# Metaformer block on one core: GpSimd sums the squares of the convolution, its other sums move to PSUM, the late half of x comes in eight loads

## The chip, the cores and the metric

The kernel runs on one core of a Trainium2 chip. The metric is the device time of one execution in microseconds (us), the median of three runs. The engines of a core work side by side, each on its own queue, and wait for one another by semaphores: TensorE (PE, matmuls), VectorE (DVE), ScalarE (ACT), GpSimd (POOL), and SyncE (SP), which here only issues DMAs. The compute memories are SBUF and, for the results of matmuls, PSUM. All data are float32.

## The reference

x has the shape (4, 64, 256, 64): batch, channels, T, F. What is computed, cut to its core:

```python
# first mixer: LayerNorm over channels, depthwise 7x7 convolution, LayerNorm over channels, MLP
n = (x - mean_c(x)) / sqrt(var_c(x) + 1e-6)
y = depthwise_conv7x7(n, dw_w) + dw_b
y = (y - mean_c(y)) * rsqrt(var_c(y) + 1e-5) * ln_g + ln_b
x = x + (gelu(y @ w1.T + b1) @ w2.T + b2) * ls
# second mixer: tokens of 64 channels, LayerNorm, projection with batch norm, recurrence over tokens
t = tokens(x)
w = batchnorm((layernorm(t)) @ W.T) * gamma + beta
for each token: state = sigmoid(w[token] + state @ V.T)
out = t + states
```

The four batches are worked in two halves of two batches. Each of the three normalisations needs sums over the 64 channels, which in this kernel lie side by side along the free dimension during the convolution.

## The kernel before, in words

All of x lies in one SBUF tile, `field`: 128 partitions (16 columns of F by 8 rows of T), and for each half m and channel c a slot pair of 264 columns (`BOTH`: two batches, 4 by 33). `arena` is a second SBUF tile that the stages share by offsets.

Loading and statistics of x. SP loads the first half in eight pieces (`x_first_in`), then four taps, then two pieces of 16 channels of the second half (`x_in`, `LATE_LOAD`); ACT issues the other two pieces in the middle of its work on the first group of channels (L377 to 378). ACT squares x in chunks of four channels (`square_x`, L641, 1056 columns); DVE adds the squares up (`sum_x2`, L852). The sums of x itself are made by PE for some channels, with matmuls against the identity into PSUM (`add_x`, L1257: the first 56 channels of the first half, the first 16 of the second), and by DVE for the rest (`sum_x`, L827, `sum_x_rest`). DVE makes the variance, ACT its root (`root`, L649), DVE the reciprocal (`inverse`, L873). Then DVE normalises x in place, eight channels at a time, in two instructions (`norm_x`, L877: less the mean, times the inverse, 2112 columns each).

Convolution. For each channel PE multiplies two shifted views of the slot by tap matrices of 192 KB, which SP loads into a ring of four, and adds a third matmul over a halo tile (`conv`, L1273). POOL issues four halo copies from SBUF to SBUF for each turn of four channels (`load_halo`, L572), into a ring of three turns, when DVE has normalised those channels and PE is done with the slot of three turns ago. The results alternate between four PSUM banks (`CONV_RING`); ACT empties a bank in two instructions (`keep_ring`, L654): y with its bias back into `field`, its square into `square2` in `arena`, two groups of eight channels deep.

Sums of y. DVE adds y up in `conv_acc` or `y_acc` (SBUF) and the squares in `square_total` (PSUM, the columns of `bank_tw`), in adds of four channels by 256 columns (`sum_conv`, L893, `sum_first_conv`, L923), and folds them (`total`, `conv_variance`). ACT takes the root of the variance (root 2 for the first half, root 3 for the second), DVE the reciprocal. ACT may not write a group of squares before DVE has added the group two before it (`conv_summed`). The order of DVE's work is written out by hand (L961 to 1036).

Weights. DVE scales w1 and W (`scale_weights`, L942); between the two halves of the convolution PE makes their means by matmuls into `bank_y` (L1301 to 1307) and DVE takes them off (`centre_weights`, L953, in the middle of the second half). The main stage waits for that (`consts`, 4).

After the convolution: `slots` runs 64 blocks of four rows through scaling (`scale_y`, L1023), transposes, the two matmuls of the MLP, the statistics of tokens and the projection. PE starts the first block (`turn_y(0, 0)`, L1391) before the last four channels of the convolution. Then comes the recurrence in four chains of steps, while POOL adds its states to the tokens (`add_states`, L352) and SP stores the output.

Of the kernel before, what the change touches and what calls it, by code (L numbers as in the profile page):

```python
# [16 lines left out]
H = C  # L17
# [35 lines left out]
ON_TENSOR = (C - LOAD, C // 4)  # L53
# [52 lines left out]
def build(nc, xa, x_blocks, taps, dw_b, ln_g, ln_b, w1t, b1, w2t, b2, ls, wt, vt, gamma, beta, out):  # L106
    ctx = ExitStack()
    with ctx:
# [19 lines left out]
        sums_at = 31 * BLOCK  # L128
        arena = sb("arena", [P, sums_at + 6 * COLS])
# [17 lines left out]
        y_acc = arena[:, x_chunk_at:x_chunk_at + QUAD * 2 * ROWS2].rearrange("p (c n) -> p c n", c=QUAD)  # L147
        conv_acc_at = square2_at + 2 * GROUP * 2 * ROWS2 + RAW_COLS
        conv_acc = arena[:, conv_acc_at:conv_acc_at + QUAD * 2 * ROWS2].rearrange("p (c n) -> p c n", c=QUAD)
        square_acc_at = conv_acc_at + SQUARES * BOTH  # L150
        square_acc = arena[:, square_acc_at:square_acc_at + SQUARES * BOTH].rearrange("p (c q) -> p c q", c=SQUARES)
        assert square_acc_at + SQUARES * BOTH <= 30 * BLOCK
# [37 lines left out]
        sum1, sum2, sum1_b = (arena[:, at:at + BOTH] for at in range(sums_at, sums_at + 3 * BOTH, BOTH))  # L190
# [6 lines left out]
        bn_parts = sb("bn_parts", [P, BLOCKS, nc.vector.BN_STATS_DIM])  # L197
        bn = sb("bn", [P, 8])
        sums = arena[:, 30 * BLOCK:31 * BLOCK].rearrange("p (i n) -> p i n", i=2)
        sum2_b_at = x_chunk_at + SQUARES * BOTH  # L200
        assert sum2_b_at + BOTH <= square2_at
        sum2_b = arena[:, sum2_b_at:sum2_b_at + BOTH]
        means, inverses = (sum1, sum1_b), (sum2, sum2_b)
# [26 lines left out]
        bank_o = pb("bank_o", 512)  # L230
        x_sum = [bank[:, 0:BOTH] for bank in (bank_o, bank_y)]
# [9 lines left out]
        x_in = [sem(f"x_in{k}") for k in range(C // LATE_LOAD)]  # L241
# [3 lines left out]
        x_summed, squared1, square_summed = sem("x_summed"), sem("squared1"), sem("square_summed")  # L245
        var_ready, std_ready = sem("var_ready"), sem("std_ready")
        normed1 = sem("normed1")
        conv_done, conv_kept, conv_summed = sem("conv_done"), sem("conv_kept"), sem("conv_summed")
        conv_added = sem("conv_added")
# [114 lines left out]
        def by_row(ap):  # L364
            return ap.rearrange("p (x t) -> p x t", t=BT)

# [173 lines left out]
        def _(pool):  # L540
# [41 lines left out]
            for k in range(5):  # L582
                load_halo(0, k * TAP_RING, k)
            with rolled(pool, 5 * TAP_RING, 14 * TAP_RING, CONV_TURN) as i:
                for k in range(5, 5 + HALO_RING):
                    load_halo(0, i + (k - 5) * TAP_RING, k)
            for k in range(14, 16):
                load_halo(0, k * TAP_RING, k)
            with rolled(pool, 0, 15 * TAP_RING, CONV_TURN) as i:
                for k in range(16, 16 + HALO_RING):  # L590
                    load_halo(1, i + (k - 16) * TAP_RING, k)
            load_halo(1, 15 * TAP_RING, 31)
# [47 lines left out]
        def _(act):  # L640
            def square_x(n):  # L641

                m, piece = divmod(n, PIECES)
                act.wait_ge(x_in[piece // (PIECES // 4)] if m else x_first_in[piece // 2], 16)
# [41 lines left out]
            root(0, inverses[0])  # L686
            act.wait_ge(bias_in, 16)
            for n in range(PIECES, EARLY_SQUARES):
                square_x(n)

# [833 lines left out]
```

## Time and profile before

The runs took 757.81, 759.61 and 759.91 us, the median 759.61. The profiled execution took 757.03 us; its span from the first to the last instruction is 755.1 us, at a mean granted PE clock of 0.963.

| | |
|---|---|
| PE busy | 677.5 us, 90% |
| DVE busy | 620.8 us, 82% |
| ACT busy | 490.6 us, 65% |
| POOL busy | 274.5 us, 36% |
| convolution (L1284, L1286) | 142.8 and 79.7 us of PE in 512 and 256 matmul records |
| taps (192 KB each) | 2.9 us from issue to landing, median of 128 |
| halo copies (73.5 KB each) | 3.2 us from issue to landing, median of 128 |
| late half of x, issued by ACT (2112 KB each) | 12.6 us from issue to landing, median of 2 |
| scaling of 264 columns by a number (L968) | 0.30 us |
| subtraction of 256 columns, all in SBUF (L937) | 0.42 us |
| reciprocal of 264 columns (L875) | 1.80 us |

A float32 matmul leaves two records in the trace. Busy time is an average over stages; which engine sets the end of a stage is read from the chain of waits and from the table by stage. The last stage, where SP stores the output, begins near 675 us.

### The profile page before, as it was taken

What the parts mean: (1) busy time and instruction counts of PE and PEld (TensorE: products, weight loads), DVE (VectorE), ACT (ScalarE), POOL (GpSimd) and SP (SyncE); (2) the same over time, 40 slices, a digit from 0 to 9 for tenths busy, and PEclk for the clock granted to TensorE, in tenths of its full rate; (3) what the DMA queues carried; (4) which work ended last, traced back from release to release, by engine and by line L of the source; (5) the groups of instructions that cost most, each with busy time, mean ns of one, the idle gap of its engine ahead of it and who ended that gap; (6) DMA issues with size and microseconds to landing.
All of it is one profiled execution on the core that took longest, in us unless ns stands there. A gap on an engine that the chain in (4) does not pass through costs nothing.

```text
span 755.1 us, 13012 instructions
## 1 busy us (share of the span) xinstructions
PE 677.5 (90%) x2939; PEld 395.8 (52%) x2939; DVE 620.8 (82%) x1037; ACT 490.6 (65%) x851; POOL 274.5 (36%) x259
## 2 busy tenths in 40 slices
PE   6974999779996899999999899999999997799992
PEld 5863887568885634444444344443344443466661
DVE  5894599999999587888888788886888878788887
ACT  6532777435663587777777577775777774587882
POOL 1651343135342003223223223222232235019995
PEclk9986999979998999999999999999999999899997
DMA  9958777557775313444444444434444445649995
GB/s 372 369 131 280 193 193 183 140 122 193 201 198 132 108 29 98 127 127 149 134 140 143 112 133 146 140 127 126 135 145 140 134 146 181 256 161 339 419 404 202
DMA packets 76366, 136.08 MB, mean 180 GB/s; under 512 B 14736, under 2 KB 49104, under 8 KB 74784
## 3 DMA queue, kind: packets, MB, share of 16 engines
q1 hardware_dynamic: 69152, 121.26, 49.1%
q0 software_dynamic: 6880, 10.01, 5.9%
q10 hardware_dynamic: 288, 4.33, 1.7%
q8 instruction: 13, 0.21, 0.1%
q14 instruction: 33, 0.27, 0.1%
HBM read 92.08 MB, written 33.80 MB: 167 GB/s over the span
## 4 chain that ended last, share of the span: by engine, by line
PE 64%; DVE 26%; issue 4%; DMA 3%; ACT 2%; DVEq 0%; POOL 0%; ACTq 0%; SPq 0%; POOLq 0%
PE bank_h L1334 15%; PE bank_o L1366 15%; PE bank_h L1417 9%; PE bank_tw L1359 8%; DVE arena L825 8%; PE bank_h L1284 4%; DVE bank_tw L825 4%; DVE field L884 4%; PE bank_o L1260 4%; PE bank_y L1324 4%; PE bank_tw L1316 3%; DVE field L885 3%; DMA arena<-in_taps 2%; PE bank_h L1286 2%; DVE bank_h L1181 1%
## 5 line engine op out<-in xcount | busy, mean ns | idle before, releaser
L600 POOL TENSOR_TENSOR arena<-t_var,half 128x8 f32<-128x8 f32 x64 | 105.8, 1652 | 292.4 <-DVE t_var L1045 292.4
L1284 PE MATMUL bank_h<-field,arena 128*128 (+1 forms) x512 | 142.8, 403 | 33.6 <-DMA arena<-in_taps 14.4
L726 ACT ACTIVATE arena<-bank_h,b_all 128x1024 f32<-128x1024 f32 x128 | 136.5, 1131 | 0.0
L1284 PEld LDWEIGHTS bank_h<-field,arena 128*128 128x128 f32 x512 | 100.4, 201 | 57.1 <-issue 35.7
L1334 PE MATMUL bank_h<-y_t,w_c 64*128 64x512 f32 x512 | 128.7, 621 | 1.4 <-ACT arena L726 1.4
L1366 PE MATMUL bank_o<-arena,w_s 128*64 128x512 f32 x512 | 124.0, 605 | 0.3 <-DVE arena L1109 0.3
L378 POOL DMA_DIRECT2D arena<-field x128 | 78.6, 619 | 123.3 <-PE bank_h L1286 102.5
L660 ACT ACTIVATE field<-bank_h,dwb 128x256 f32 (+1 forms) x128 | 60.9, 476 | 82.8 <-PE bank_h L1286 82.5
L1181 DVE SCALAR_TENSOR_TENSOR bank_h<-field,bn,bank_h 128x256 f32<-128x256 f32 (+1 forms) x188 | 76.4, 459 | 13.9 <-PE bank_h L1417 12.1
L1109 DVE SCALAR_TENSOR_TENSOR arena<-bank_o,cols,arena 128x512 f32<-128x512 f32 x64 | 48.1, 751 | 39.3 <-PE bank_o L1366 38.4
L1286 PE MATMUL bank_h<-arena 96*128 96x256 f32 x256 | 79.7, 393 | 0.0
L356 POOL TENSOR_TENSOR arena<-arena,field 128x1024 f32<-128x1024 f32 x30 | 69.5, 2370 | 25.9 <-ACT field L781 25.9
L745 ACT ACTIVATE bank_tw<-bank_tw 128x512 f32<-128x512 f32 x62 | 36.1, 582 | 62.7 <-DVE t_sum L1061 62.6
L1366 PEld LDWEIGHTS bank_o<-arena,w_s 128*64 128x64 f32 x512 | 31.2, 136 | 84.9 <-issue 84.9
L1029 DVE TENSOR_TENSOR arena<-field 128x512 f32 (+1 forms) x64 | 68.5, 1070 | 4.4 <-PE bank_y L1324 4.3
L1359 PE MATMUL bank_tw<-arena,w_diag 128*128 128x512 f32 x118 | 66.3, 644 | 5.0 <-DVE arena L1074 4.7
L1334 PEld LDWEIGHTS bank_h<-y_t,w_c 64*128 64x128 f32 x512 | 44.5, 188 | 43.5 <-issue 43.3
L1417 PE MATMUL bank_h<-field,v_diag 128*128 (+1 forms) x248 | 62.3, 395 | 3.8 <-ACT field L781 2.6
L781 ACT ACTIVATE field<-bank_h,bn 128x256 f32 (+1 forms) x128 | 55.4, 475 | 13.5 <-DVE bank_h L1181 12.9
L739 ACT ACTIVATE arena<-arena 128x512 f32<-128x512 f32 x63 | 39.8, 631 | 34.0 <-DVE arena L1109 33.8
L663 ACT ACTIVATE arena<-bank_h,dwb 128x256 f32 (+1 forms) x128 | 60.2, 471 | 0.0
L1286 PEld LDWEIGHTS bank_h<-arena 96*128 96x128 f32 x256 | 51.2, 200 | 7.8
(138 smaller groups left out, 939.1 us busy)
## 6 DMA issues: line engine op xcount, KB each, us to landing
arena<-in_taps SPq DMA_DIRECT2D x128, 192.0 KB, 2.9
arena<-in_x_blocks SPq DMA_DIRECT2D x64, 256.0 KB, 2.7
t_dram<-arena SPq DMA_DIRECT2D x64, 256.0 KB, 2.9
arena<-t_dram SPq DMA_DIRECT2D x32, 512.0 KB, 6.2
out<-arena SPq DMA_DIRECT2D x32, 512.0 KB, 5.4
arena<-r_dram SPq DMA_DIRECT2D x120, 128.0 KB, 2.9
arena<-field POOLq DMA_DIRECT2D x128, 73.5 KB, 3.2
field<-in_xa SPq DMA_DIRECT2D x8, 1056.0 KB, 12.0
```

Source lines behind the costliest of these rows:

```text
L356: return eng.tensor_tensor(at, at, by_strip[:, strip], ALU.add)
L378: return eng.dma_start(halo[to:to + HALO_F * R_IN, k, :, to_at:to_at + HALO_RUN], slots_of[source:source + HALO_F * R_IN, m, bass.ds(2 * i ...
L600: pool.tensor_tensor(r, t_var[:, (k - 5) % 4, :].rearrange("p (t g) -> p t g", g=2), half[:].rearrange("p (t g) -> p t g", g=2), ALU.pow). ...
L726: nc.scalar.activation(hidden[:, kk % 2, q, :], bank_h[q][:], ACT.Gelu_apprx_tanh, bias=b1_all[:, q:q + 1]).then_inc(gelu_done, 1)
L825: return dve.tensor_tensor(out, a, b, ALU.add)
L1181: last = dve.scalar_tensor_tensor(to, wx, bn[:, 6:7], to, ALU.mult, ALU.add)
L1284: pe.matmul(conv_out[j], tap_ring[:, j, shift * P:(shift + 1) * P], strips[:, m, c, :, :, shift:shift + R_OUT], start=(shift == 0), stop=F ...
L1286: pe.matmul(conv_out[j], tap_ring[0:HALO, j, 2 * P:3 * P], halo_strips[:, group, j, :, :, 0:R_OUT], start=False, stop=True).then_inc(conv_ ...
L1334: last = pe.matmul(bank_h[q][:, g * BLOCK:(g + 1) * BLOCK], w1_c[gp, q * P:(q + 1) * P], y_t[gp, kk, :], start=True, stop=True)
L1359: pe.matmul(bank_w, w_diag[:], t_norm, start=True, stop=True).then_inc(wx_done, 1)
L1366: last = pe.matmul(bank_o[g * C:(g + 1) * C, :], w2_s[:, q, :], hidden[:, kk, q, g * BLOCK:(g + 1) * BLOCK], start=(q == 0), stop=(q == 1))
L1417: pe.matmul(pre[lane], v_diag[:], y, start=True, stop=True).then_inc(vy_done[lane], 1)
```

## The change

GpSimd (`add_squares`) adds the squares of the convolution into `square_total`, which moves from PSUM into `arena`. It does so three turns behind its halo copies, whose loops are now written out. The total of y moves from SBUF into PSUM (`y_total`, the columns of `bank_tw`), for both halves; `sum_conv` adds only y. The means of x (one for each half) and one inverse for both lie in PSUM, in the columns of the former `bank_o` and `bank_y`, which are now one tile `bank_oy`; `keep_mean` copies the mean there, `inverse` writes there. PE sums 24 instead of 16 channels of the second half of x, into a bank of the convolution, from which ACT copies the sum (`x_part`); the fourth channel of the convolution waits for that copy (`x_part_kept`). DVE's chunks of x begin at channel 24. ACT issues the late half of the second x in eight loads of four channels, one after each four channels that it keeps, instead of two of 16. The root of the second x stands between the two turns of ACT's seventh group instead of after it. PE's matmuls for the means of the weights stand behind 15 of the 16 turns of the second half, after the last normalisation, and DVE's `centre_weights` behind its seventh group of the second half. DVE's order is written anew.

```diff
-ON_TENSOR = (C - LOAD, C // 4)
+ON_TENSOR = (C - LOAD, 24)
...
-        square_total = bank_tw[:].rearrange("p (c n) -> p c n", c=QUAD)
-        bank_y = pb("bank_y", 512)
+        y_total = bank_tw[:].rearrange("p (c n) -> p c n", c=QUAD)
+        bank_oy = pb("bank_oy", 1024)
+        bank_o, bank_y = bank_oy[:, 0:512], bank_oy[:, 512:1024]
...
-        x_sum = [bank[:, 0:BOTH] for bank in (bank_o, bank_y)]
+        means = [bank_oy[:, at:at + BOTH] for at in (0, 2 * BOTH)]
+        x_sum = [means[0], bank_h[1][:, 512:512 + BOTH]]
+        inverse_x = bank_oy[:, BOTH:2 * BOTH]
+        w1_mean, wt_mean, b1_add = bank_y[:, 0:HID], bank_y[:, HID:HID + H], bank_o[:, 0:2]
...
+        def second_x(eng, c):
+
+            eng.wait_ge(x_in[c // LATE_LOAD] if c < HALF else x_late_in[(c - HALF) // SQUARES], 16)
...
+            def add_squares(turn):
+
+                group, quad = divmod(turn, GROUP // QUAD)
+                pool.wait_ge(conv_kept, (turn + 1) * QUAD)
+                kept = square2[:, group % 2, quad * QUAD:(quad + 1) * QUAD, :]
+                if group % GROUPS:
+                    pool.wait_ge(squares_added, turn)
+                    pool.tensor_tensor(square_total, square_total, kept, ALU.add).then_inc(squares_added, 1)
+                elif quad:
+                    if group:
+                        pool.wait_ge(squares_taken, 1)
+                    pool.tensor_tensor(square_total, square2[:, group % 2, 0:QUAD, :], kept, ALU.add).then_inc(
+                        squares_added, 2)
+
+            for turn in range(NP * C // TAP_RING + HALO_RING):
+                if turn < NP * C // TAP_RING:
+                    m, i = divmod(turn * TAP_RING, C)
+                    load_halo(m, i, turn)
+                if turn >= HALO_RING:
+                    add_squares(turn - HALO_RING)
...
                 if past(m * GROUPS + g, 2):
-                    act.wait_ge(conv_summed, g + (m * GROUPS - 1))
+                    act.wait_ge(squares_added, g * 2 + (m * GROUPS - 1) * 2)
...
-                        if (g, i) == (0, 0):
-                            for k in range(2, C // LATE_LOAD):
-                                load_x(act, 1, k * LATE_LOAD, LATE_LOAD, x_in[k])
+                        late = g * GROUP + i
+                        if late < HALF:
+                            load_x(act, 1, HALF + late, SQUARES, x_late_in[late // SQUARES])
...
+            act.wait_ge(x_summed, 2)
+            nc.scalar.activation(x_part, x_sum[1], ACT.Copy).then_inc(x_part_kept, 1)
...
-                keep_conv(0, g, g % 2)
                 if g == GROUPS - 2:
-                    root(1, inverses[1])
+                    act.wait_ge(squares_added, (g - 1) * 2)
+                    keep_ring(0, g, g % 2, 0)
+                    root(1, x_variance)
+                    keep_ring(0, g, g % 2, CONV_RING)
...
+            def inverse(n, to, ap):
                 dve.wait_ge(std_ready, n + 1)
-                link(dve.reciprocal(ap, ap))
+                link(dve.reciprocal(to, ap))
+
+            def keep_mean(m):
+                link(dve.tensor_scalar(means[m], x_mean, 1.0, None, ALU.mult))
...
+            def sum_conv(m, g, quads=(0, 1)):
+
+                acc = by_batch(y_total)
+                for quad in quads:
+                    dve.wait_ge(conv_kept, m * C + g * GROUP + (quad + 1) * QUAD)
+                    if g:
+                        link(add(acc, acc, conv_at(m, g, quad * QUAD)))
+                    elif quad:
+                        link(add(acc, conv_at(m, g, 0), conv_at(m, g, QUAD)))
...
-                    link(add(sum1_b, x_chunk[:, 0], x_chunk[:, 1]))
-                    dve.wait_ge(x_summed, 2)
-                    link(add(sum1_b, sum1_b, x_sum[1]))
+                    link(add(x_mean, x_chunk[:, 0], x_chunk[:, 1]))
+                    dve.wait_ge(x_part_kept, 1)
+                    link(add(x_mean, x_mean, x_part))
...
+            x_parts = (24, 32, 40, 52, C)
+            for j in range(3, GROUPS):
+                norm_x(0, j)
+                n = EARLY_SQUARES + 2 * (j - 3)
+                sum_x2(n)
+                sum_x2(n + 1)
+                if j > 3:
+                    sum_x(x_parts[j - 4], x_parts[j - 3])
+            sum_conv(0, 0)
+            sum_x2(NP * PIECES - 2)
+            sum_x2(NP * PIECES - 1)
+            variance(x_mean, x_variance, x_variance, EPS_CHANNEL, scratch1)
+            keep_mean(1)
+            sum_conv(0, 1)
+            inverse(1, inverse_x, x_variance)
+            for j in range(3):
+                norm_x(1, j)
+                sum_conv(0, j + 2)
...
+            dve.wait_ge(squares_added, 2 * GROUPS)
+            dve.tensor_reduce(sums[:, 1, :], square_total.rearrange("p c n -> p n c"), X, ALU.add).then_inc(squares_taken, 1)
...
             sum_conv(1, 5)
-            inverse(2, r_slots[:, 0])
             sum_conv(1, 6)
+            centre_weights()
...
+                    elif j == CONV_RING - 1:
+                        pe.wait_ge(x_part_kept, 1)
...
             pe.wait_ge(x_in[0], 16)
-            add_x(1, 0, ON_TENSOR[1], True, True)
+            add_x(1, 0, LATE_LOAD, True, False)
+            pe.wait_ge(x_in[1], 16)
+            add_x(1, LATE_LOAD, ON_TENSOR[1] - LATE_LOAD, False, True)
...
-            pe.wait_ge(weights_in, 16 * WEIGHT_DMAS)
-            pe.wait_ge(consts, 3)
-            pe.matmul(bank_y[:, 0:HID], same_g[:], w1_g, start=True, stop=True)
...
             with rolled(pe, 0, 15 * TAP_RING, CONV_TURN) as i:
                 for t in range(16, 16 + HALO_RING):
                     conv(1, i + (t - 16) * TAP_RING, t)
+
+            pe.wait_ge(normed1, NP * C)
+            pe.wait_ge(weights_in, 16 * WEIGHT_DMAS)
+            pe.wait_ge(consts, 3)
+            pe.matmul(w1_mean, same_g[:], w1_g, start=True, stop=True)
```

## Rows read from the trace of the kernel before

**Rows 1.** Table by stage: busy (count) by engine, PE clock, DMA share, GB/s
```profile
62.00:66.00 4.00, 2.93 (x6) 1.85 (x6) 0.00 (x0) 0.55 (x2) 0.00 (x0) 0.50 1.01 337
...
94.00:130.00 36.00, 34.84 (x156) 28.79 (x156) 34.83 (x23) 27.25 (x58) 14.74 (x24) 1.00 0.74 191
...
190.00:220.00 30.00, 29.20 (x133) 24.40 (x132) 29.04 (x21) 18.74 (x45) 12.29 (x20) 1.00 0.75 199
...
45.00:265.00 220.00, 188.04 (x796) 154.76 (x796) 187.90 (x145) 120.72 (x274) 74.03 (x121) 0.92 0.65 175
```

**Rows 2.** PE in order of time: start, us, [idle before]
```profile
33.10 7.39 PE L1260 MATMUL bank_y<-field,ident 128*128 128x264 f32 x32 [0.52 <-DMA field<-in_xa]
...
45.28 2.05 PE L1284 MATMUL bank_h<-field,arena 128*128 128x256 f32 x4 [4.79 <-DMA arena<-field]
...
78.58 1.03 PE L1284 MATMUL bank_h<-field,arena 128*128 x4
...
79.88 1.03 PE L1284 MATMUL bank_h<-field,arena 128*128 x4
```

**Rows 3.** Chain of waits, 250 to 300 us (start, us, what)
```profile
254.14 1.08 DVE arena L1029
...
255.35 0.63 PE bank_y L1324 x4
```

**Rows 4.** Waits (total, times, longest), 57 to 74, then 45 to 265
```profile
PE bank_h L1284 <- DMA arena<-in_taps: 10.2, 2, 5.5
...
PE bank_h L1284 <- ACT arena L663: 10.3, 2, 5.4
...
ACT field L652 <- DVE field L939: 9.2, 1, 9.2
...
PE bank_h L1284 <- DMA arena<-field: 8.7, 2, 4.8
```

**Rows 5.** Weight set-up in order of time, on PE and on DVE
```profile
155.90 0.60 PE L1303 MATMUL bank_y<-arena,same_g 128*128 128x256 f32 x2
...
156.59 0.60 PE L1306 MATMUL bank_o<-cols,arena 64*128 64x1 f32 x4
...
56.21 0.36 DVE L950 TENSOR_TENSOR same_h<-ident 128x64 f32<-128x64 f32 x2
...
178.86 0.45 DVE L957 TENSOR_TENSOR w_diag<-arena,bank_y 64x64 f32<-64x64 f32 x2
```

**Rows 6.** DVE's groups, 0 to 270 us: | busy, mean ns | idle before
```profile
L825 DVE TENSOR_TENSOR arena<-arena 128x1056 f32<-128x1056 f32 x30 | 37.7, 1258 | 7.4 <-ACT arena L646 6.5
...
L885 DVE TENSOR_TENSOR field<-field,arena 128x2112 f32<-128x2112 f32 x15 | 35.4, 2358 | 1.9 <-DVE field L884 0.5
...
L825 DVE TENSOR_TENSOR bank_tw<-bank_tw,arena 128x1024 f32<-128x1024 f32 x28 | 34.4, 1228 | 9.7 <-ACT arena L663 9.3
...
L825 DVE TENSOR_TENSOR arena<-arena,field 128x1024 f32<-128x1024 f32 x28 | 34.2, 1221 | 4.1 <-ACT arena L663 3.4
```

**Rows 7.** POOL's groups of the whole span
```profile
L378 POOL DMA_DIRECT2D arena<-field x128 | 78.6, 619 | 123.3 <-PE bank_h L1286 102.5 <-DVE field L885 19.9 <-issue 0.6
...
L356 POOL TENSOR_TENSOR arena<-arena,field 128x1024 f32<-128x1024 f32 x30 | 69.5, 2370 | 25.9 <-ACT field L781 25.9
```

**Rows 8.** DVE's groups, 655 to 676 (no POOL adds), 678 to 741 (with)
```profile
L1181 DVE SCALAR_TENSOR_TENSOR bank_h<-field,bn,bank_h 128x256 f32<-128x256 f32 x23 | 11.0, 484 | 0.8 <-PE bank_h L1417 0.8
...
L1181 DVE SCALAR_TENSOR_TENSOR bank_h<-field,bn,bank_h 128x256 f32<-128x256 f32 x119 | 53.0, 489 | 10.7 <-PE bank_h L1417 10.0 <-issue 0.3
```

**Rows 9.** POOL and DVE in order of time, 743 to 746 us
```profile
742.65 4.33 DVE L356 TENSOR_TENSOR arena<-arena,field 128x1024 f32<-128x1024 f32 x1 [0.83 <-ACT field L781]
...
743.55 2.36 POOL L356 TENSOR_TENSOR arena<-arena,field 128x1024 f32<-128x1024 f32 x1
```

**Rows 10.** DMA issues (KB, us to landing), 0 to 60, 57 to 70
```profile
field<-in_xa SPq DMA_DIRECT2D x2, 2112.0 KB, 25.7
...
arena<-in_taps SPq DMA_DIRECT2D x2, 192.0 KB, 10.9
```

More of the change, by code:

```diff
@@ L197, in build @@
         bn_parts = sb("bn_parts", [P, BLOCKS, nc.vector.BN_STATS_DIM])
+        x_part = bn_parts[:].rearrange("p a s -> p (a s)")[:, 0:BOTH]
         bn = sb("bn", [P, 8])
[L199 to L203, printed above, removed]
         scratch1 = square_acc[:, 0, :]
@@ L685, in _ @@
                 square_x(n)
-            root(0, inverses[0])
+            root(0, x_variance)
             act.wait_ge(bias_in, 16)
@@ L829, in sum_x @@
                 chunks = [flat(inner[:, 1, c:c + SQUARES]) for c in range(start, end, SQUARES)]
-                dve.wait_ge(x_in[(end - 1) // LATE_LOAD], 16)
+                for c in range(start, end, SQUARES):
+                    second_x(dve, c)
                 if start == ON_TENSOR[1]:
-                    dve.wait_ge(x_in[start // LATE_LOAD], 16)
                     link(add(x_chunk, chunks[0], chunks[1]))
@@ L881, in each @@
                 def each(s):
-                    return s[m].unsqueeze(1).to_broadcast([P, end - start, BOTH])
-                link(dve.tensor_tensor(at, at, each(means), ALU.subtract))
-                dve.tensor_tensor(at, at, each(inverses), ALU.mult).then_inc(normed1, end - start)
+                    return s.unsqueeze(1).to_broadcast([P, end - start, BOTH])
+                link(dve.tensor_tensor(at, at, each(means[m]), ALU.subtract))
+                dve.tensor_tensor(at, at, each(inverse_x), ALU.mult).then_inc(normed1, end - start)
             def by_batch(acc):
@@ L966, in _ @@
             dve.wait_ge(x_summed, 1)
-            link(add(sum1, sum1, x_sum[0]))
-            link(dve.tensor_scalar(sum1, sum1, 1.0 / C, None, ALU.mult))
-            variance(means[0], inverses[0], inverses[0], EPS_CHANNEL, scratch1)
-            inverse(0, inverses[0])
+            link(add(x_mean, x_mean, x_sum[0]))
+            link(dve.tensor_scalar(x_mean, x_mean, 1.0 / C, None, ALU.mult))
+            variance(x_mean, x_variance, x_variance, EPS_CHANNEL, scratch1)
+            keep_mean(0)
+            inverse(0, inverse_x, x_variance)
             norm_x(0, 0, 0, TAP_RING)
@@ L979, in _ @@
             scale_weights()
-            for g in range(6):
-                sum_conv(0, g)
-                for n in range(EARLY_SQUARES + 2 * g, EARLY_SQUARES + 2 * g + 2):
-                    sum_x2(n)
-                if g + 3 < GROUPS:
-                    norm_x(0, g + 3)
-                if g >= 2:
-                    sum_x(ON_TENSOR[1] + 12 * (g - 2), ON_TENSOR[1] + 12 * (g - 1))
-            variance(means[1], inverses[1], inverses[1], EPS_CHANNEL, scratch1)
-            inverse(1, inverses[1])
@@ L1019, in _ @@
+            inverse(2, r_slots[:, 0], r_slots[:, 0])
             sum_conv(1, 5)
[L1020 removed]
             sum_conv(1, 6)
+            centre_weights()
             def scale_y(n, kk):
@@ L1298, in _ @@
                 conv(0, t * TAP_RING, t)
-            pe.wait_ge(weights_in, 16 * WEIGHT_DMAS)
-            pe.wait_ge(consts, 3)
-            pe.matmul(bank_y[:, 0:HID], same_g[:], w1_g, start=True, stop=True)
-            pe.matmul(bank_y[:, HID:HID + H], same_g[:], wt_8, start=True, stop=True)
-            for q in range(2):
-                last = pe.matmul(bank_o[:, q:q + 1], w1_raw[0:C, q * P:(q + 1) * P], lnb_col[0:C, :], start=True, stop=True)
-            last.then_inc(setup_pe, 1)
             with rolled(pe, 0, 15 * TAP_RING, CONV_TURN) as i:
@@ L1311, in _ @@
                     conv(1, i + (t - 16) * TAP_RING, t)
+            pe.wait_ge(normed1, NP * C)
+            pe.wait_ge(weights_in, 16 * WEIGHT_DMAS)
+            pe.wait_ge(consts, 3)
+            pe.matmul(w1_mean, same_g[:], w1_g, start=True, stop=True)
+            pe.matmul(wt_mean, same_g[:], wt_8, start=True, stop=True)
+            for q in range(2):
+                last = pe.matmul(b1_add[:, q:q + 1], w1_raw[0:C, q * P:(q + 1) * P], lnb_col[0:C, :], start=True, stop=True)
+            last.then_inc(setup_pe, 1)
             def turn_t(tile):
```

134 lines of the change are left out of this document (44 added, 90 removed).

## The prediction

> **What bounds the kernel now.** I read in the order page, table by stage, waits, chain, single engines. The convolution (about 45 to 265 us of the span) is the part that the change touches. In the table by stage [rows 1] VectorE (DVE) is busy 0.97 of 94 to 130 and of 190 to 220 us, TensorE (PE) nearly as much, GpSimd (POOL) 0.41: DVE and PE run close together, and POOL has room. A channel of the convolution costs PE 1.30 us when nothing stops it, as the two neighbours at 78.58 and 79.88 show [rows 2]. In 190 to 220 it is 133 matmul records, 6 a channel, so 22.2 channels in 30 us or 1.35 us; in 94 to 130 156 records give 26 channels in 36 us or 1.38 us [rows 1]; the difference to 1.30 are short waits for taps. I take 1.36.
>
> The chain of waits ends this stretch with DVE's scaled y at 254.14 and PE's transpose of it at 255.35; the convolution began at 45.28 [rows 2, 3]. So 124 channels took 210.1 us. At 1.36 they need 168.6; 41.4 us are stops. By the waits [rows 4]: taps at 57 to 74 us 10.2, ScalarE (ACT) twice 10.3, halo 3.9 (8.7 less the 4.8 ahead of the start); with 2.0 for y ahead of 255.35 and 1.3 for the weight matmuls [rows 5] that is 27.7. The other 13.7 are the restarts: after stops of 4 to 5.5 us four matmuls took 2.05 us, as at 45.28, instead of 1.03 [rows 2], the granted clock standing at 0.50 of full speed in 62 to 66 [rows 1], the 1.2 GHz level; six restarts, some 2.3 us each. Behind the 2.0 us ahead of 255.35 there is none.
>
> The three later stops have one cause. ACT waits in its square roots for DVE's variance (twice, the second time 9.2 us [rows 4]), can't empty the convolution's banks, and PE stands; the halo stop is DVE's late normalisation. DVE is late because it sums y, y squared and x squared one after the other. So DVE bounds 94 to 255 us, and the queue of loads bounds 57 to 74.
>
> **The change, part by part.** *Squares to GpSimd.* DVE loses 28 adds of 1.228 us and 2 of 1.229 [rows 6]: 36.9 us. Two x adds of 1.257 go (10 chunks are left on DVE instead of 12): 2.5. It gains two copies of the mean at 0.30 (as the scaling of 264 columns in the same stretch); the first lies beside ACT's root. DVE's 187.9 us between 45 and 265 [rows 1] become about 149, against PE's 169, so DVE is no longer the bound if its cover holds. POOL gains 30 adds of 128x1024. The nearest row is its own add of that size, 2.370 us [rows 7]. A turn of four channels costs POOL 4 x 0.619 + 2.37 = 4.85 us and some gaps, against PE's 4 x 1.36 = 5.44: it fits with 0.6 to spare. A gap at a change between DMA issue and add is not in the trace: below, none (the adds follow each other without one); above I allow 0.5 at each of two changes, 5.85 a turn. I take 5.2. The halo of a turn is wanted two turns after the slot is free, so POOL may lag some 5 us first. Behind POOL's wait for kept squares stand its next four halo copies, behind these PE.
>
> *Operands in PSUM.* The same adds with a PSUM total and without took 1.228 and 1.221 us [rows 6], so sums of y into PSUM cost nothing. The normalisation with mean and inverse from PSUM: at best 2.36 as now; at worst 0.06 more for each instruction (a 256-column one with PSUM took 0.489 [rows 8], one without 0.42), 2 us over 32 of them. I take 0. What PSUM does matters beside POOL: DVE's instruction with one PSUM operand took 484 ns ahead of POOL's adds and 489 among them, while DVE's add with both inputs in SBUF took 4.33 us instead of the 1.22 of rows 6 and ended about 1.1 us after the second of POOL's adds, which kept their 2.36 [rows 8, 9]. So I take it that the y sums and normalisations run beside POOL's adds, and the sums of x and x squared don't. The Trainium skill, "SBUF — State Buffer", section "Who interferes with whom", has the same split: two SBUF inputs contend with a GpSimd instruction that reads SBUF, one does not, and the later one blocks fully. By that rule the 4.33 us are the wait for the adds, as the trace has it, and the statistics are exposed to (b) below.
>
> *DVE's way to the second half.* From 56.6 us (weights scaled [rows 5]) it has 5 normalisations of 4.72, 12 adds of squares at 1.26 with 1.1 of folding, 9 adds of x at 1.26 with 1.9 of folding and scaling, three y adds of 1.23, 1.5 of variance and copy, 1.8 of reciprocal, one normalisation [rows 6]: 65 us, so 121. But the last squares come from ACT when channel 48 is kept: 45.3 + 48 x 1.36 + 4 (below) + 1.0 to keep and 1.08 to square = 116.7. Then follow on DVE the last add and folding 2.4, variance and copy 1.5, two y adds 2.5, reciprocal 1.8, normalisation 4.7: 129.6; with halo issue 2.5 and landing 3.2 (median of all) 135.3. PE ends its first half at 45.3 + 64 x 1.36 + 4 = 136.3. Cover of 1.0 us; one or two waits of up to 2.37 for POOL's adds cost 0 to 5; I take 1.5. In the second half DVE has some 71 us of work for 82 of PE's; the variance of the first half's y is done near 168, and ACT asks for its root near 204: that stop goes. ACT, busy 0.76 of 94 to 130 [rows 1], gains one DMA issue a turn in the first half, and its square root of x stands after channel 52, where the four banks give PE 5.4 us.
>
> *Eight loads.* Today ACT issues two of 2112 KB at once, taps then land in 10.9 us [rows 10] instead of 2.9, the median of all, and SP's queue of taps stands with them. The 12 us of transfer (57 to 70) now spread over eight turns, 43 us, where taps and halos take 0.74 of the DMA engines [rows 1]; 0.26 x 43 = 11 us are free. Between nothing and 8 us (1 us for each load); I take 4.
>
> *Start.* Eight more matmul sums of x on PE: 16 (two records each) took 7.39 us from 33.10 [rows 2], so 24 end at 44.2 if the second load is there (issued by 13.5, landing 25.7 later [rows 10]: 39). That is inside the wait for the halo, and with 1.1 us idle instead of 4.8 I expect the 2.4 GHz level at once, and no slow first restart. ACT's copy of the sum goes beside it.
>
> *Weights at the end.* Their means take the PSUM columns in which x's mean and inverse lie, so they wait for the last normalisation and stand behind 15 turns of PE. DVE's part was hidden; now on the path: 1.3 matmuls, then DVE's 0.95 (four instructions, from the one of 0.45 on) [rows 5] and the y scaling 1.08 [rows 3], handoffs 0.3. PE's transpose and its last four channels are queued behind: 3.6 us instead of 2.0 + 1.3.
>
> *After the convolution.* DVE has one add less, 1.15; POOL's last add ends 2.4 us after the last channel, ahead of DVE's total, but can hold up one y scaling by about that much. 0.
>
> **Sum.** Stops after: 4 + 1.5 + 3.6 = 9.1 us instead of 41.4, gain 32.3. The profiled execution took 757.03 us (span 755.1 and 1.9 around it): 724.7. The runs' median is 2.6 higher, so I say 727. At 1.30 us a channel and without the 4 and the 1.5 it is 714; at the upper ends (2 + 4 + 3.5 more) 737.
>
> **Rivals.** (a) *GpSimd sets the pace.* A turn of POOL longer than 5.44 us is PE's turn from then on. At 6.0 us 31 turns cost 17 more: 744. For it: the spare is 0.6 us. Against: POOL's DMA issues follow one another without gaps, and so do its adds.
>
> (b) *The port of the statistics.* In the first half DVE's 22 two-SBUF adds meet some 10 POOL adds. If each costs DVE a whole 2.37, its 121 becomes 145, where halos want it by 136.3 - 5.7 = 130.6: 14 late, 12.5 more than the 1.5 taken, 740. Against: POOL's adds come one in 5.4 us and DVE's in runs.
>
> (c) *The loads still starve taps.* The eight loads cost 12 us of stop, as much as the two now move in, instead of 4: 735. For: 0.74 + 0.26 fills the DMA engines; against: no load is over 528 KB.
>
> (d) *Slower: POOL holds DVE whatever the operands.* If normalisations and y sums wait for POOL's adds too, the two run in a row: 149 + 30 x 2.37 = 220 us of DVE. Of the 32 us in which DVE now idles (220 less 187.9 [rows 1]) the tap stop and its two restarts go, 10.2 + 4.6, and 17 stay: 237 against 220, 17 slower, 777. It decides once more than about 54 of the 71 us of adds come on top. Against: 484 and 489 ns in rows 8. "Perfetto Trace Analysis" of the Trainium skill, section "Optimizing Scalar/DVE Operations", warns that moving work between the two might not help as they share a read port; the trace bears that out for two SBUF operands alone.
>
> **Chances.** Forecast 0.62, (a) 0.15, (b) 0.09, (c) 0.07, (d) 0.07. The range 714 to 746 takes in the first four but for some tails. 0.3% or 2.3 us is what runs can tell. Faster 0.90, same 0.03 (tail of a and b), slower 0.07.
>
> **What would show it.** The transpose of y near 223 us instead of 255.35; PE waits for taps in 45 to 90 below 5 us in all; no 5 us stop of PE for ACT; DVE below 0.9 in the second half; POOL's add at 2.4 us; normalisations at 2.36. Wrong if POOL's turn is 6 us with PE waiting for halos (a), if DVE's 1056-column adds show 3 us and more on average (b), if taps land in over 5 us until 95 (c), or if normalisations stretch (d).

## The result, and the profile after

The changed kernel takes 750.88 us (median of 4 runs, 749.38 to 753.66) against 759.76 in the same session: ratio 0.9888 [0.9846, 0.9929]. The interval lies below 1, so it is faster, but by 8.9 us (1.1%) and not by the 32 forecast, and its time lies above the range. The profiled execution took 749.64 us with a span of 747.5.

Table by stage of the changed kernel, the stages of [rows 1] and the stretch of 66 to 94 us: busy time (count) of PE, PEld, DVE, ACT and POOL, granted clock, DMA share, GB/s:

```profile
62.00:66.00 4.00, 3.96 (x17) 3.08 (x16) 3.96 (x3) 2.70 (x6) 3.98 (x5) 0.90 0.99 259
66.00:94.00 28.00, 23.07 (x99) 18.08 (x100) 23.47 (x11) 18.02 (x38) 19.76 (x21) 1.00 0.99 243
94.00:130.00 36.00, 32.88 (x146) 26.87 (x145) 32.91 (x19) 24.95 (x53) 27.91 (x30) 1.00 0.83 209
190.00:220.00 30.00, 29.56 (x133) 24.30 (x132) 27.71 (x19) 18.27 (x45) 28.38 (x30) 1.00 0.75 203
```

Read the counts of PE, 6 a channel. In 190 to 220 us they are 133, the same as before, 1.35 us a channel. In 94 to 130 they fell from 156 to 146, and in 66 to 94 they are 99, a channel in 1.70 us, with the DMA engines busy at 0.99; before, this stretch had 97, as it held one of the long stops for taps. What is missing against the forecast lies mostly in the first half of the convolution, the first 64 of its 128 channels.

TensorE of the changed kernel in order of time (start, us, operation, idle time before it and what ended it); 156.15 is the first matmul behind the last stop for a halo, where the second half begins, 238.96 the first matmul for the means of the weights, 243.41 the transpose of the first y:

```profile
46.53 1.10 PE L1287 MATMUL bank_h<-field,arena 128*128 128x256 f32 x4 [2.02 <-DMA arena<-field]
...
58.70 1.42 PE L1287 MATMUL bank_h<-field,arena 128*128 128x256 f32 x4 [2.74 <-DMA arena<-in_taps]
68.75 1.13 PE L1287 MATMUL bank_h<-field,arena 128*128 x4 [1.30 <-DMA arena<-in_taps]
...
141.49 2.05 PE L1287 MATMUL bank_h<-field,arena 128*128 128x256 f32 x4 [5.38 <-ACT arena L683]
156.15 1.13 PE L1287 MATMUL bank_h<-field,arena 128*128 x4 [2.43 <-DMA arena<-field]
...
238.96 0.60 PE L1313 MATMUL bank_oy<-arena,same_g 128*128 128x256 f32 x2
...
243.41 0.82 PE L1330 MATMUL bank_oy<-ident,arena 128*128 128x128 f32 x4 [3.15 <-DVE arena L1030]
```

The first half took 156.15 - 46.53 = 109.6 us where the forecast has some 92.5; the second half with the weights took 87.3 where it has 85.2. The first four matmuls took 1.10 us behind 2.02 of idle time, where [rows 2] have 2.05 behind 4.79: the slow restart at the convolution's start went, as forecast, but the convolution began 1.2 us later, as its halo landed later.

Waits in 45 to 265 us (total, times, longest): of the kernel before, for taps, then of the changed kernel, beside [rows 4]:

```profile
PE bank_h L1284 <- DMA arena<-in_taps: 14.4, 12, 5.5
```

```profile
PE bank_h L1287 <- DMA arena<-in_taps: 11.0, 15, 2.7
ACT arena L672 <- DVE arena L896: 8.4, 1, 8.4
PE bank_h L1287 <- ACT arena L683: 6.3, 2, 5.4
```

Before, the taps stopped PE for 14.4 us, 10.2 of them in the two long stops; now for 11.0, in fifteen short ones, of which twelve with 9.9 us lie in the first half. So the stops for taps shrank by no more than 3.4 us and one slow restart. And ACT's square root of x waits 8.4 us for DVE's variance, as long as before (8.5), so that PE stops 5.38 us at 141.49. The wait of 9.2 us at the second root [rows 4] is gone.

DVE's groups of the changed kernel, 0 to 270 us, then POOL's of the whole span (busy, mean ns | idle before):

```profile
L850 DVE TENSOR_TENSOR arena<-arena 128x1056 f32<-128x1056 f32 x30 | 43.8, 1460 | 13.8 <-ACT arena L666 13.1
L913 DVE TENSOR_TENSOR field<-field,bank_oy 128x2112 f32<-128x2112 f32 x15 | 35.3, 2354 | 2.4 <-DVE field L912 1.0
...
L850 DVE TENSOR_TENSOR bank_tw<-bank_tw,field 128x1024 f32<-128x1024 f32 x28 | 34.4, 1228 | 5.8 <-ACT arena L683 5.3
L850 DVE TENSOR_TENSOR arena<-arena,field 128x1056 f32<-128x1056 f32 x8 | 16.3, 2033 | 0.3
```

```profile
L386 POOL DMA_DIRECT2D arena<-field x128 | 78.7, 620 | 48.2 <-PE bank_h L1289 40.1 <-DVE field L913 6.9 <-issue 0.9
L597 POOL TENSOR_TENSOR arena<-arena 128x1024 f32<-128x1024 f32 x28 | 66.8, 2385 | 13.8 <-ACT arena L683 13.4
```

With one operand in PSUM nothing moved: 2354 ns for the normalisation (2358 in [rows 6]) and 1228 for the sums of y (1228). With both inputs in SBUF the adds went from 1258 to 1460 and 2033 ns on average. POOL's own adds kept their time (2385, before 2370 [rows 7]). How such meetings look, DVE first (the second and the third of the three adds at 121.44 also by themselves) and then POOL, in order of time:

```profile
117.38 4.03 DVE L850 TENSOR_TENSOR arena<-arena 128x1056 f32<-128x1056 f32 x1
121.44 5.88 DVE L850 TENSOR_TENSOR arena<-arena,field 128x1056 f32<-128x1056 f32 x3
122.73 1.26 DVE L850 TENSOR_TENSOR arena<-arena,field 128x1056 f32<-128x1056 f32 x1
124.02 3.29 DVE L850 TENSOR_TENSOR arena<-arena,field 128x1056 f32<-128x1056 f32 x1
...
128.55 2.93 DVE L850 TENSOR_TENSOR arena<-arena,bn_parts 128x264 f32<-128x264 f32 x1
```

```profile
117.92 2.35 POOL L597 TENSOR_TENSOR arena<-arena 128x1024 f32<-128x1024 f32 x1
123.68 2.51 POOL L597 TENSOR_TENSOR arena<-arena 128x1024 f32<-128x1024 f32 x1
128.82 2.36 POOL L597 TENSOR_TENSOR arena<-arena 128x1024 f32<-128x1024 f32 x1
```

Three adds of 1.26 make 3.77 us and took 5.88, all of the 2.1 us more in the third; an add of 264 columns, elsewhere 0.43, took 2.93 and ended 0.3 us after POOL's. Ten of POOL's adds met a two-SBUF add in this way, each held up one of them, and the mean loss is 1.9 us. Summed over DVE's two-SBUF adds up to the second half the excess is some 19 us: 30 x 0.20 and 8 x 0.78 by the two groups above, 2.5 by this add of 264 columns, and 4.3 by three others.

DMA issues of the changed kernel in 66 to 94 us (KB each, median us to landing), beside [rows 10]:

```profile
arena<-in_taps SPq DMA_DIRECT2D x17, 192.0 KB, 4.2
field<-in_xa ACTq DMA_DIRECT2D x4, 528.0 KB, 4.8
```

### The profile page after: what moved, and what is told of

It reads as the page before. It is cut to its first block, busy times and chain, and to the rows that moved or that the text cites. A ratio compares the mean times of both kernels' runs of the same rounds, so it can differ in the third digit from the quotient of the medians.

```text
span 747.5 us, 12930 instructions
## 1 busy us (share of the span) xinstructions
PE 678.9 (91%) x2955; PEld 397.0 (53%) x2955; DVE 609.0 (81%) x1007; ACT 491.2 (66%) x852; POOL 345.1 (46%) x289
## 4 chain that ended last, share of the span: by engine, by line
PE 74%; DVE 11%; DMA 8%; issue 4%; ACT 2%; POOL 1%; DVEq 0%; SPq 0%; ACTq 0%; POOLq 0%
PE bank_h L1340 15%; PE bank_oy L1372 15%; PE bank_h L1423 10%; PE bank_h L1287 9%; PE bank_tw L1365 8%; DMA arena<-in_taps 6%; PE bank_h L1289 4%; DVE arena L850 4%; PE bank_oy L1261 4%; PE bank_oy L1330 4%; PE bank_tw L1322 4%; DMA arena<-field 1%; DVE arena L360 1%; DVE arena L1030 1%; DMA field<-in_xa 1%
## 5 line engine op out<-in xcount | busy, mean ns | idle before, releaser
L617 POOL TENSOR_TENSOR arena<-t_var,half 128x8 f32<-128x8 f32 x64 | 105.6, 1650 | 268.2 <-DVE t_var L1046 268.2
L1287 PE MATMUL bank_h<-field,arena 128*128 (+1 forms) x512 | 138.2, 393 | 22.6 <-DMA arena<-in_taps 11.0
L1372 PE MATMUL bank_oy<-arena,w_s 128*64 128x512 f32 x512 | 124.0, 605 | 0.6 <-DVE arena L1110 0.6
L1287 PEld LDWEIGHTS bank_h<-field,arena 128*128 128x128 f32 x512 | 96.2, 194 | 48.0 <-issue 31.3
L680 ACT ACTIVATE field<-bank_h,dwb 128x256 f32<-128x256 f32 (+1 forms) x128 | 60.6, 474 | 73.1 <-PE bank_h L1289 72.9
L1182 DVE SCALAR_TENSOR_TENSOR bank_h<-field,bn,bank_h 128x256 f32<-128x256 f32 (+1 forms) x188 | 76.3, 459 | 13.8 <-PE bank_h L1423 13.1
L1110 DVE SCALAR_TENSOR_TENSOR arena<-bank_oy,cols,arena 128x512 f32<-128x512 f32 x64 | 48.0, 750 | 41.2 <-PE bank_oy L1372 40.8
L1289 PE MATMUL bank_h<-arena 96*128 96x256 f32 x256 | 78.0, 386 | 0.0
L1030 DVE TENSOR_TENSOR arena<-field 128x512 f32 (+1 forms) x64 | 70.8, 1107 | 7.5 <-PE bank_oy L1330 7.1
L1372 PEld LDWEIGHTS bank_oy<-arena,w_s 128*64 128x64 f32 x512 | 31.2, 136 | 84.9 <-issue 84.9
L597 POOL TENSOR_TENSOR arena<-arena 128x1024 f32<-128x1024 f32 x28 | 66.8, 2385 | 13.8 <-ACT arena L683 13.4
L850 DVE TENSOR_TENSOR arena<-arena 128x1056 f32<-128x1056 f32 (+2 forms) x38 | 50.4, 1326 | 14.1 <-ACT arena L666 13.1
```

Source lines behind the costliest of these rows:

```text
L617: pool.tensor_tensor(r, t_var[:, (k - 5) % 4, :].rearrange("p (t g) -> p t g", g=2), half[:].rearrange("p (t g) -> p t g", g=2), ALU.pow). ...
L850: return dve.tensor_tensor(out, a, b, ALU.add)
L1030: dve.tensor_tensor(y_scaled.rearrange("p (t g c) -> p t g c", t=BT, g=2), y[:, m, bass.ds(t2, BT), :, :], r[:, m, n % PAIR_BLOCKS].unsque ...
L1287: pe.matmul(conv_out[j], tap_ring[:, j, shift * P:(shift + 1) * P], strips[:, m, c, :, :, shift:shift + R_OUT], start=(shift == 0), stop=F ...
L1289: pe.matmul(conv_out[j], tap_ring[0:HALO, j, 2 * P:3 * P], halo_strips[:, group, j, :, :, 0:R_OUT], start=False, stop=True).then_inc(conv_ ...
L1372: last = pe.matmul(bank_o[g * C:(g + 1) * C, :], w2_s[:, q, :], hidden[:, kk, q, g * BLOCK:(g + 1) * BLOCK], start=(q == 0), stop=(q == 1))
```

## The experiments

All of them change the changed kernel. Its own ratio to the kernel before, 0.9888 [0.9846, 0.9929], is what theirs stand against. The kernel before took 757.5 to 758.1 us in the sessions of the experiments and 759.76 in that of the change, so a difference of two medians can be off by some 2 us; where it matters, the gain against the kernel before of each one's own session stands beside it. The theories at first: L, DVE's statistics wait for POOL's adds; T, the late half of x makes the taps late; and, if neither or both fall short, a third cause.

**POOL's adds narrowed to one column of each channel** (the first add of each half stays whole; the kernel leaves the rest of the squares out):

```diff
-pool.tensor_tensor(square_total, square_total, kept, ALU.add)
+pool.tensor_tensor(square_total[:, :, 0:1], square_total[:, :, 0:1], kept[:, :, 0:1], ALU.add)
```

> GpSimd's adds touch one column instead of 256 (the first one stays whole in each half), with all their waits in place; 28 of 30 adds of squares are left out in substance. Theory L (DVE's adds with two SBUF inputs wait for GpSimd's adds, some 19 us in the first half): the stop of PE at the root of x near 136 us goes, the second half starts near 144 us instead of 156, and the run takes 739 us (736 to 743). Theory T (late taps alone pace the first half): the second half starts at 152 us or later, 747 us or more.

Measured: 737.81 us, ratio 0.9733 [0.9680, 0.9787]. DVE's groups of this kernel, 0 to 270 us:

```profile
L850 DVE TENSOR_TENSOR arena<-arena 128x1056 f32<-128x1056 f32 x30 | 37.7, 1257 | 25.6 <-ACT arena L666 25.0
L850 DVE TENSOR_TENSOR arena<-arena,field 128x1056 f32<-128x1056 f32 x8 | 10.1, 1258 | 0.3
```

The adds are back at 1257 ns, the stop at 141 is gone, and PE still waits 13.5 us for taps; these took back some of the gain, as the second half starts at 149.55 us and not near 144. So L is worth 13.1 us by the medians (11.1 against the kernel before of each session). 2.8 of them lie behind the transpose of y: from it to the first output of the blocks (DVE's L1110) it is 15.7 us instead of 18.5. In the changed kernel PE stands 3.15 us ahead of that transpose, and the last four channels behind it begin at a granted clock of 0.50 (244 to 246 us), the 1.2 GHz level; here it stands 2.18 us, the clock stays at 1.00, and they take 1.7 us less. The other 1.1 us are DVE's, whose scalings of y take 1.08 us again, where one took 2.46. The edit also shortens POOL's turn, so by itself it doesn't tell DVE's wait from POOL's own time; the run with squares in PSUM, below, does.

**Taps cut short** (behind the first four, 32 of their 384 columns are loaded; the kernel leaves the others out):

```diff
-sp.dma_start(tap_ring[:, slot, :], taps[c]).then_inc(taps_in[slot], 16)
+n = 32 if past(k, TAP_RING) else TAP_COLS
+sp.dma_start(tap_ring[:, slot, 0:n], taps[c, :, 0:n]).then_inc(taps_in[slot], 16)
```

> Each tap load behind the first four moves 32 of 384 columns, so the convolution works on stale taps; all else as in the changed kernel. Theory T: PE no longer waits for taps between 55 and 105 us, the first half needs some 13 us less of PE, and the second half starts near 143 us: 735 to 739 us. Theory L: DVE's waits for GpSimd's adds stay, the second half starts at 149 us or later, 742 us or more; the second half of the convolution itself gets some 3 us shorter by either.

Measured: 740.15 us, 0.9752 [0.9721, 0.9783], between what the two theories expected. TensorE of this kernel in order of time:

```profile
137.34 2.05 PE L1288 MATMUL bank_h<-field,arena 128*128 128x256 f32 x4 [9.06 <-ACT arena L684]
```

The waits for taps fell from 11.0 to 4.7 us, and PE, earlier now, stood 9.06 us for the root of x instead of 5.38: part of what the taps gave was taken back by L, and the second half starts at 150.69 us, as L had it (149 or later).

**Both at once:**

> Narrow GpSimd adds and short tap loads together. If the two causes are all that the forecast missed, the second half starts near 132 to 136 us, PE's transpose of the first y near 219, and the run takes 722 to 728 us. If a third cause is left, it stays above 732 us.

Measured: 721.84 us, 0.9512 [0.9468, 0.9555]. Waits of PE, and PE in order of time:

```profile
PE bank_h L1288 <- DMA arena<-in_taps: 3.1, 7, 1.0
```

```profile
220.53 0.63 PE L1331 MATMUL bank_oy<-ident,arena 128*128 128x128 f32 x4 [2.18 <-DVE arena L1031]
```

The transpose of y stands at 220.5, where the forecast has 223. So no third cause is needed. Alone the two edits gave 13.1 and 10.7 us by the medians, together 29.0 (11.1, 8.7 and 27.0 against the kernel before of each session): each removal lets PE run into the other cause (the root's stop grew by 3.7, the waits for taps by 2.5), which is about what the pair gave on top of the sum. The first half shows it from the other side. It took 89.3 us here, 104.7 with L alone, 103.5 with the late taps alone, and 109.6 with both: 15.4 and 14.2 us alone, but 20.3 and not 29.6 together. While PE stands for one cause, the work that the other makes late catches up.

**The late half of x in two loads again:**

```diff
-late = g * GROUP + i
-if late < HALF:
-    load_x(act, 1, HALF + late, SQUARES, x_late_in[late // SQUARES])
+if (g, i) == (0, 0):
+    for k in range(2, C // LATE_LOAD):
+        load_x(act, 1, k * LATE_LOAD, LATE_LOAD, x_in[k])
```

> The late half of x comes in two loads of 16 channels as in the kernel before, all else as in the changed kernel. If the total of bytes beside the taps is what costs, the stop is one of 12 to 15 us at 57 to 74 us instead of many small ones, and the run takes 748 to 754 us, as the changed kernel. If the eight loads are what helped, it is slower, 755 us or more; if cutting them up is what hurts, 745 us or less.

Measured: 754.82 us, 0.9951 [0.9926, 0.9976]. TensorE of this kernel in order of time, and the table by stage:

```profile
64.26 2.07 PE L1286 MATMUL bank_h<-field,arena 128*128 128x256 f32 x4 [8.68 <-DMA arena<-in_taps]
```

```profile
57.00:66.00 9.00, 1.74 (x4) 1.46 (x5) 6.56 (x9) 0.42 (x2) 0.00 (x0) 0.59 1.03 331
```

Two loads stop PE 16.4 us for taps in all, eight 11.0, and the medians differ by some 4 us (the two intervals touch), with the time between the two ranges expected. Splitting the bytes is worth about that; it doesn't take their cost away.

**All of the late half loaded by SP before the taps**, the eight loads of ACT dropped:

```diff
-            for k in range(2):
+            for k in range(4):
                 load_x(sp, 1, k * LATE_LOAD, LATE_LOAD, x_in[k])
```

> SP issues all four pieces of the second half of x ahead of the convolution, ACT none; all else as in the changed kernel. Theory T: taps land in about 3 us from the start, the late-tap waits of 55 to 105 us go (some 13 us); in exchange the loads end some 10 us later than before and reach into the first halo copies, so the convolution starts 2 to 5 us later. 741 to 747 us. If the taps were not what paced the first half, 751 us or more.

Measured: 748.60 us, 0.9878 [0.9856, 0.9900]: not told apart from the eight loads, and above what was expected. TensorE of this kernel:

```profile
54.16 2.04 PE L1283 MATMUL bank_h<-field,arena 128*128 128x256 f32 x4 [9.44 <-DMA arena<-field]
...
141.36 2.04 PE L1283 MATMUL bank_h<-field,arena 128*128 128x256 f32 x4 [7.78 <-ACT arena L682]
```

The taps no longer matter (4.0 us of waits), but the first halo lands behind these bytes, 7.6 us later, with the slow restart of 2.04 us back, and the root of x stops PE at the same 141 us as ever: DVE's lateness is what both orders run into.

**The running sum of x squared in PSUM for the second half** (the sums of y use these columns only afterwards, and the means and the inverse move behind them; so the first sum of y is issued after the last square):

```diff
+square_late = bank_twoy[:, 0:SQUARES * BOTH].rearrange("p (c q) -> p c q", c=SQUARES)
...
-add(square_acc, square_acc, square_at(n)).then_inc(square_summed, 1)
+acc = square_late if m else square_acc
+add(acc, acc, square_at(n)).then_inc(square_summed, 1)
```

> The running sum of the squares of the second half of x lies in PSUM, so that 12 of DVE's 22 late adds have one SBUF input; the sums of x stay in SBUF, GpSimd's adds are whole. Theory L: these 12 adds are back at 1.26 us beside GpSimd's adds, DVE's waits fall from some 19 us to 10 to 13, and the run gains 4 to 7 us on the changed kernel: 744 to 747 us. If GpSimd's own time and not the two SBUF inputs is what counted, 750 us or more, and the adds stay near 1.46 us.

Measured: 745.55 us, 0.9840 [0.9812, 0.9867]. DVE's groups of this kernel, 0 to 270 us:

```profile
L853 DVE TENSOR_TENSOR bank_twoy<-bank_twoy,arena 128x1056 f32<-128x1056 f32 x14 | 17.7, 1265 | 11.3 <-ACT arena L669 11.1
L853 DVE TENSOR_TENSOR arena<-arena,field 128x1056 f32<-128x1056 f32 x8 | 16.3, 2032 | 0.3
```

In one kernel and one stretch, the adds with a PSUM total take 1265 ns and those without 2032. One of the former, at 131.16, lies wholly within an add of POOL (130.60 to 132.97) and took 1.27 us. That is L once more, without touching POOL's work. By the medians it gives 5.3 us (3.1 against the kernel before of each session); the two intervals overlap, so the gain in time is not shown as the adds are.

**The two last edits together** (late half before the taps, squares in PSUM):

> Both: all of x loaded ahead of the convolution and the squares' sum in PSUM. If the two causes add as the runs so far say, 735 to 741 us.

Measured: 744.12 us, 0.9827 [0.9798, 0.9855], some 3 us over the expectation. The late start stays, and behind it one stop for DVE's normalisation:

```profile
147.10 1.88 PE L1290 MATMUL bank_h<-field,arena 128*128 x4 [4.28 <-DMA arena<-field]
```

**The same with only half of the late half loaded early**, and the last 16 channels left to ACT in four loads, one in every second turn:

> The squares' sum in PSUM; SP issues three of the four pieces of the second half of x ahead of the convolution, ACT the last 16 channels in four loads, one in every second turn. The start should be less late than with all four ahead, and taps wait in four turns only: 735 to 741 us, within 3 us of all four ahead.

Measured: 747.05 us, 0.9854 [0.9810, 0.9898], a miss: no better than with all eight loads (745.55), though within 3 us of the run before. TensorE of this kernel:

```profile
69.40 2.07 PE L1294 MATMUL bank_h<-field,arena 128*128 x4 [2.89 <-DMA arena<-in_taps]
...
83.98 1.12 PE L1294 MATMUL bank_h<-field,arena 128*128 x4 [0.99 <-DMA arena<-in_taps]
...
97.69 1.13 PE L1294 MATMUL bank_h<-field,arena 128*128 x4 [2.62 <-DMA arena<-in_taps]
...
111.88 1.13 PE L1294 MATMUL bank_h<-field,arena 128*128 x4 [3.05 <-DMA arena<-in_taps]
```

Single loads of 528 KB with a free turn between them still cost 2.6 to 3.1 us three times, and 1.0 once. So it is not the sum of bytes over a stretch alone: one load in the way of a tap can be enough, if the tap has no time to spare. That asked for a test of room.

**Eight slots for taps instead of four** (the four new ones lie where the transposed y is kept later):

```diff
+TAP_SLOTS = 8
...
-if past(k, TAP_RING):
-    sp.wait_ge(conv_done, k - TAP_RING + 1)
+if past(k, TAP_SLOTS):
+    sp.wait_ge(conv_done, k - TAP_SLOTS + 1)
```

> The changed kernel with a ring of eight slots for the taps instead of four (the four new ones lie where the transposed y is kept later), nothing else. Theory W (the taps of 192 KB are late because each of them has to travel within the time of four channels, while a load of x shares the 16 DMA engines with it): with eight slots a tap has twice the time, the 11 us of tap stops nearly vanish, and the time is 740 to 744, the stretch of the adds (root stop of 5 us and more) remaining. Theory B (the 16 engines are full, share 0.99 at 243 GB/s in 66 to 94 us of the changed kernel, so that more room cannot bring the bytes sooner): the stops only move by the four taps more that are there at the start, some 4 times 0.8 us, and the time is 747 to 751, with 7 us or more of tap stops left.

Measured: 738.88 us, 0.9748 [0.9707, 0.9788]. Table by stage of this kernel, its DMA issues of the same stretch, and TensorE in order of time:

```profile
66.00:94.00 28.00, 22.70 (x100) 18.30 (x99) 26.37 (x14) 18.87 (x41) 21.23 (x23) 1.00 1.07 278
```

```profile
field<-in_xa ACTq DMA_DIRECT2D x5, 528.0 KB, 8.7
arena<-in_taps SPq DMA_DIRECT2D x9, 192.0 KB, 9.6
y_wide<-in_taps SPq DMA_DIRECT2D x8, 192.0 KB, 10.2
```

```profile
132.57 2.04 PE L1293 MATMUL bank_h<-field,y_wide 128*128 128x256 f32 x4 [5.22 <-ACT arena L689]
```

A tap now takes 9.6 to 10.2 us to land instead of 4.2, and yet PE's waits for taps fell from 9.9 to 5.8 us in 45 to 130; the DMA engines that looked full at 243 GB/s moved 278. So 243 GB/s was no limit, B with its 747 to 751 falls, and lateness for want of room (W) has the time, 1 us below its range. But the stops have not vanished, and where the gain lies says why: 16 channels are done 8.1 us earlier than in the changed kernel (at 66.7 instead of 74.8, of which 1.2 are an earlier start), the next 16 take 27.5 us against 27.4, and the second half 3.5 us less. While one load of x after the other comes, more room did not speed PE up; whether the DMA engines are full there at 278 GB/s is open. The root's stop stays at 5.2 us, as W has it. "Perfetto Trace Analysis" of the Trainium skill, section "Optimization Strategy", reads a gap that comes back again and again on the engine that should be busy as a possible want of buffers; the fifteen tap stops are such a gap, and this run agrees with the page as far as their sum fell from 11.0 to 5.8 us.

**Eight slots and the sum of squares in PSUM:**

> The ring of eight slots and the running sum of squares of the late half of x in PSUM together. Theory W (late for lack of room): 734 to 738, the tap stops and the stop for the root of x both gone but for 3 us. Theory B (the DMA engines are full): 742 to 746, as with the sum in PSUM alone (745.55), with 7 us or more of tap stops left.

Measured: 734.57 us, 0.9672 [0.9634, 0.9710], below both kernels, and the lowest time without work left out. Its waits:

```profile
ACT arena L681 <- DVE arena L909: 8.3, 1, 8.3
PE bank_h L1300 <- ACT arena L692: 6.3, 2, 5.3
```

The time is in W's range, but its stop for the root was to be gone and still takes 5.3 us: PE comes to that point 10 us earlier than in the changed kernel (131.0 instead of 141.5), and DVE, whose sums of x still wait for POOL (2159 ns on average), is late for it again.

## Why the prediction was wrong, step by step

Two terms of the sum were mis-sized, both in the first half, and one place was left out. The profiled execution was to take 724.7 us and took 749.6. Of the 25 us between, 17.1 lie in the first half, 2.1 in the second, 1.2 ahead of the convolution, and 1.9 and 2.4 in two stretches after it.

- **"Eight loads ... I take 4"** failed. PE waits 9.9 us for taps in the first half, and 11.0 in all. Of short waits the 1.36 us a channel had some 3.8 in it already (64 x 0.06, an estimate), but with L taken out the late taps cost the first half 14.2 us. The working shared out DMA bandwidth over 43 us (0.26 of it free) and called that cover. A tap has to land within four channels, so what counts is the load in front of it; rival (c), with 12, was near the price, at a chance of 0.07.
- **"Handoff ... I take 1.5"** failed. It let one or two waits for POOL's adds fall on the last steps only. DVE's whole way from 56.6 us to the second half is full of two-SBUF adds, and the excess was 19 us, ten meetings of 1.9: rival (b) in mechanism, with its "some 10 POOL adds", and nearly in size (24), at a chance of 0.09. Against (b) it was held that POOL's adds come one in 5.4 us and DVE's in runs; but a run of adds is just what meets the next of POOL's.
- **(b) and (c) were kept as alternatives.** They cost the same engine at different times, so both could come, and both did. With 1.5 and 4 the first half comes to 92.5 us; it took 109.6. Nor did the signs set for them show either: DVE's 1056-column adds average 1.58 us over both groups, where (b) was to show 3, and taps landed in 4.2 us, where (c) was to show over 5. Both signs were averages, and the cost lay in single adds and single taps.
- **"After the convolution ... 0"** failed. The text saw that POOL's last adds can hold up a scaling of y, and priced it at nothing. The scaling ahead of the transpose took 2.03 us instead of 1.08, so the weights at the end came to 4.45 us (238.96 to 243.41) and not 3.6. PE stood so long that the four channels behind it began at half the clock, and they took 1.7 us more than before; with a second scaling of 2.46 us the first output of the blocks came 18.5 us after the transpose instead of 16.6. Another 2.4 us went between there and the end of the span. From POOL's first instruction on a block (L617) to the end it is 475.4 us before and 477.8 after, 475.2 with narrowed adds, but 477.2 with narrowed adds and short taps, and 475.3 with half of the late half loaded early, where the adds are whole; so it does not follow POOL's adds, and why is open.

Right were these. DVE is no longer the bound of the second half (0.92 busy, though not under 0.9, and PE at 1.35 us a channel). POOL's turn fits: its adds came 4.78 us apart when nothing stopped them (152.49, then 157.27), against 5.2 taken, so (a) fell. Normalisations and sums of y run beside POOL unchanged, so (d) fell. The stop at the second root went. With the two causes taken out, 721.84 us is what the remaining steps had promised (727 less the 5.5 allowed for them), with some luck: the first half still took 2.3 us more than its 87.0, and the kernel before was 2 us faster in that session.

## What to carry to other kernels

Before work goes to GpSimd, list what the engine it relieves keeps: for each GpSimd add that meets VectorE instructions with two SBUF inputs on the path, price most of that add (here 1.9 us of 2.4), and a total kept in PSUM takes it out of that. A bulk load beside a ring of small ones is not covered by free bandwidth but by slots: compare the landing time of one bulk load and one small one (4.8 + 2.9 us here, an estimate) with the time that the ring holds (5.4 us with four slots, 10.9 with eight). Rivals that act on the same chain at different places are not alternatives: both can come, and as their stops overlap, the two together cost less than their sum, and taking out one alone gives less than its price.

## What was not expected of the hardware

- In each of the ten meetings one add of DVE waited to the end: one of 1056 columns ended 1.1 us after POOL's, whether it had begun 1.6 us behind the start of POOL's or 0.55 ahead of it. In six of them DVE was in an add that had begun 0.9 to 1.2 us ahead of POOL's. That one ran through in its 1.26 us, and the next one waited, as the second and the third add at 121.44 show beside POOL's at 123.68; where DVE's add reached 0.3 us into POOL's, POOL's took 2.51 and 2.54 us, and 2.35 to 2.38 otherwise. "SBUF — State Buffer" of the Trainium skill, section "Who interferes with whom", has it that the order of issue decides which of the two blocks. Eight of the ten meetings in this trace agree with that. In two, at 117.38 and 128.55, DVE had begun 0.55 and 0.27 us ahead of POOL by the trace's starts and waited all the same; starts of POOL in a profile are rough, so which of the two was issued first there is open.
- Single loads of 528 KB, 12 to 17 us apart and landing in 6.3 us (median), held PE up for taps of 192 KB by 2.6 to 3.1 us in three of four cases and by 1.0 in the fourth.
- A DMA share of 0.99 at 243 GB/s was no ceiling: with more transfers queued the same stretch showed 278 GB/s at 1.07, and with two loads of 2112 KB 57 to 66 us showed 331 at 1.03.
